# Four graph layers on one core: tiles of the next two slabs loaded between a slab's row pieces

### Which function is being tuned?

```python
A = adj + eye;  D = 1 / sqrt(sum(A, axis=1))          # layers 0 and 2
x = x + relu((A * D[:, None] * D[None, :]) @ (h @ W) + b)      # layer 0
x = x + hyperbolic(h, adj, weight, bias)               # layer 1: adj @ x_tangent inside
x = x + ((A * D[:, None] * D[None, :]) @ h) @ W.T + b  # layer 2
x = x + relu(adj @ (h @ W))                            # layer 3
# in each layer  h = max(layernorm(x), 0)
```

### Which lines change?

The upward sweep goes by phases. In phase r TensorE takes the tiles of slab r + 2 in columns 0 to r - 2, then the diagonal tile r - 1, then column r - 1 of the slabs r to r + 2. The phase's tiles are loaded alternately with the pieces of slab r, and the diagonal tile r ahead of the last two loads. Three slabs are so open at once: the row sums get a third bank (`o_ps`), and six slabs instead of four leave a part in layer 0 (`HELD`). The downward sweep of layer 0 takes its first tiles in another order. Some durations in the table of the plan change, too.

```diff
-HELD = 4
+HELD = 6
+AHEAD = 2
+SUM_BANKS = AHEAD + 1
+def phase(r):
+    far = min(r + AHEAD, SLABS)
+    early = [(far, c) for c in range(r - 1)] if far < SLABS else []
+    return early + [(r - 1, r - 1)] + [(i, r - 1) for i in range(r, min(far, LAST) + 1)]
+def first_loads():
+    steps = [("tile", 0, 0)] + [("piece", 0, k) for k in range(LAST)]
+    for r in range(1, SLABS):
+        tiles = [("tile", i, c) for i, c in phase(r) if i != c]
+        own = [("piece", r, k) for k in range(LAST - r)]
+        row = []
+        while own or tiles:
+            if own:
+                row.append(own.pop(0))
+            if tiles:
+                row.append(tiles.pop(0))
+        row.insert(max(0, len(row) - 2), ("tile", r, r))
+        steps += row
+    return steps
...
-    for i in range(SLABS):
-        for c in range(i - 1):
-            add(i, c, first(i), sums=True)
-        if i:
-            add(i - 1, i - 1, first(i - 1))
-            add(i, i - 1, first(i), sums=True)
-    for i, c in [(5, 6), (4, 5), (4, 6), (7, 7), (6, 7), (5, 7), (4, 7)]:
+    for r in range(1, SLABS):
+        for i, c in phase(r):
+            add(i, c, first(i), sums=i != c)
+    for i, c in [(4, 5), (3, 4), (3, 5), (7, 7), (6, 7), (5, 6), (5, 7), (4, 6), (4, 7), (3, 6), (3, 7)]:
         add(i, c, (0, "end"))
-    for i in (3, 2):
-        for c in range(LAST, i, -1):
-            add(i, c, (0, "end"))
+    for c in range(LAST, 2, -1):
+        add(2, c, (0, "end"))
...
+    loads = [("tile", tile_at(i, c, 0)) if step == "tile" else ("piece", i, c) for step, i, c in first_loads()]
...
-US = dict(hi=1.02, lo=1.2, stats0=2.1, ln0=2.0, h0=1.64, rows=2.1, eye=3.3, row_sum=0.9, deg=1.1, deg1=0.2, dpow=1.5, part=0.6,
-          sum=0.7, hT=0.6, times_w=2.1, m=2.1, dot=0.2, turn_h=1.2, hyp1=0.2, hyp1pow=1.7, hypm=0.2, hypmpow=1.7, hyp2=1.9, logs=0.4,
+US = dict(hi=1.02, lo=1.2, stats0=1.5, ln0=1.3, h0=1.64, rows=2.1, eye=1.8, row_sum=0.9, deg=1.0, deg1=0.2, dpow=1.5, part=0.6,
+          sum=0.7, hT=0.6, times_w=1.1, m=2.1, dot=0.2, turn_h=0.7, hyp1=0.2, hyp1pow=1.7, hypm=0.2, hypmpow=1.7, hyp2=1.9, logs=0.4,
...
-          tanh=1.5, stats=2.1, ln=2.2, h=1.7, send=0.1, turn=2.1, x=2.1, s_hi=0.65, s_lo=0.7)
+          tanh=1.5, stats=1.5, ln=1.8, h=1.7, send=0.1, turn=1.2, x=1.9, s_hi=0.65, s_lo=0.7)
...
-        row_ps = [m_ps[:, b, :] for b in range(2)]
+        row_ps = [m_ps[:, 0, :], m_ps[:, 1, :], o_ps[:].rearrange("p t f -> p (t f)")]
...
-                    if c == 0 and hh == 0 and i >= 3:
-                        pe.wait_ge(rows_summed, i - 2)
+                    if g == SUMMED[i][0] and hh == 0 and i > SUM_BANKS:
+                        pe.wait_ge(rows_summed, i - SUM_BANKS)
...
+                if p == 0:
+                    pe.wait_ge(rows_summed, LAST)
```

More of the change, by code:

```diff
@@ L118, in tile_at @@
     return next(g for g, t in enumerate(TILE_ORDER) if t[:2] == (i, c) and layer in [j for j, _ in t[2]])
+SUMMED = [[g for g, t in enumerate(TILE_ORDER) if t[0] == i and t[3]] for i in range(SLABS)]
 def piece_segments(i):
@@ L293, in plan @@
                     after.append(("part" if old[2] == "part" else "sum", *old[:2]))
-            if sums and i >= 2:
-                after.append(("row_sum", i - 2))
+            if sums and i > SUM_BANKS and g == SUMMED[i][0]:
+                after.append(("row_sum", i - SUM_BANKS))
             step("PE", at, ("unit", u), *after, us=JOB * len(jobs) + SUMS * sums)
@@ L308, in plan @@
             step("PE", 0, ("turn", layer, i), ("sum", layer, i), *([("x", *before_n)] if n and layer == 0 else []),
-                 *([("x", *two_back)] if two_back and layer else []), us=0.9 if layer == 1 else 2.1)
+                 *([("x", *two_back)] if two_back and layer else []), us=0.8 if layer == 1 else 1.2)
             if layer == 1:
@@ L314, in plan @@
                 step("ACT", 0, ("tanh", 1, i), ("post", 1, i))
-            step("DVE", 0, ("x", layer, i), ("tanh" if layer == 1 else "turn", layer, i), us=0.7 if layer == 3 else 2.1)
+            step("DVE", 0, ("x", layer, i), ("tanh" if layer == 1 else "turn", layer, i), us=0.7 if layer == 3 else 1.9)
             if layer == 3:
@@ L976, in _ @@
                         dve.wait_ge(rows_added, i + 1)
-                        dve.wait_ge(unit_used, 2 * tile_at(i, i - 1, 0) + 2)
-                        nc.vector.tensor_tensor(row_part[:], row_part[:], row_ps[i % 2], ALU.add).then_inc(rows_summed, 1)
+                        dve.wait_ge(unit_used, 2 * SUMMED[i][-1] + 2)
+                        nc.vector.tensor_tensor(row_part[:], row_part[:], row_ps[i % SUM_BANKS], ALU.add).then_inc(rows_summed, 1)
                     if i < LAST:
@@ L1053, in unit @@
                 if sums:
-                    if c == 0 and hh == 0 and i >= 3:
-                        pe.wait_ge(rows_summed, i - 2)
+                    if g == SUMMED[i][0] and hh == 0 and i > SUM_BANKS:
+                        pe.wait_ge(rows_summed, i - SUM_BANKS)
                     for t in range(2):
                         for part_of in (hs, ls):
-                            last = nc.tensor.matmul(row_ps[i % 2], mean_r[:], part_of[:, t * SLAB:(t + 1) * SLAB],
-                                                    start=c == 0 and hh == 0 and t == 0 and part_of is hs,
-                                                    stop=c == i - 1 and hh == 1 and t == 1 and part_of is ls)
+                            last = nc.tensor.matmul(row_ps[i % SUM_BANKS], mean_r[:], part_of[:, t * SLAB:(t + 1) * SLAB],
+                                                    start=g == SUMMED[i][0] and hh == 0 and t == 0 and part_of is hs,
+                                                    stop=g == SUMMED[i][-1] and hh == 1 and t == 1 and part_of is ls)
                 for layer, tag in jobs:
```

### What did one profiled run look like?

How to read it: one execution, slowest core, us unless ns; L and a number is a source line. 1 busy time by engine, 2 the same in 40 slices (tenths; PEclk the granted TensorE clock), 3 DMA queues, 4 the chain that set the end, 5 groups by cost and what they waited for, 6 DMA issues and landing times.

```text
span 946.8 us, 10930 instructions
## 1 busy us (share of the span) xinstructions
PE 834.0 (88%) x3680; PEld 678.7 (72%) x3680; DVE 697.9 (74%) x1315; ACT 623.0 (66%) x1038; POOL 158.5 (17%) x179
## 2 busy tenths in 40 slices
PE   0387999999866999988889999979599999999998
PEld 0266788887645878766668888858488888788886
DVE  5765777668899695888886566479946655698996
ACT  4779875556996675968866645477635544576774
POOL 3222211001320210202121112044300200000000
PEclk9998999999989999979999999999799999999999
DMA  9999997667434456766775555569365555599991
GB/s 373 422 422 421 421 394 273 236 237 283 178 134 178 178 216 216 294 242 239 267 293 189 217 197 200 215 236 354 115 243 193 206 196 205 193 378 349 388 383 42
DMA packets 34760, 246.54 MB, mean 260 GB/s; under 512 B 3856, under 2 KB 3984, under 8 KB 5136
## 3 DMA queue, kind: packets, MB, share of 16 engines
q1 hardware_dynamic: 33552, 243.74, 68.2%
q10 hardware_dynamic: 1152, 2.10, 0.6%
HBM read 243.73 MB, written 2.10 MB: 260 GB/s over the span
## 4 chain that ended last, share of the span: by engine, by line
PE 60%; DVE 15%; ACT 10%; DMA 8%; issue 4%; POOL 2%; ACTq 0%; SPq 0%; DVEq 0%; POOLq 0%
PE acc L1076 18%; PE acc L1079 18%; PE acc L1078 18%; DVE lo L757 7%; PE m_ps L1058 4%; DMA raw<-adj_rows 4%; DMA raw<-adj_tiles 4%; ACT hi L607 3%; ACT h L630 2%; DVE stats L761 1%; DVE relu_o L781 1%; ACT raw L614 1%; ACT s_hi L619 1%; DVE hyp L841 1%; POOL raw L1190 1%
## 5 line engine op out<-in xcount | busy, mean ns | idle before, releaser
L757 DVE TENSOR_TENSOR lo<-raw,hi 128x1024 fp32r<-128x1024 f32 x404 | 484.8, 1229 | 168.4 <-ACT hi L607 163.7
L607 ACT CAST hi<-raw 128x1024 fp32r<-128x1024 f32 x404 | 416.3, 1050 | 252.4 <-PE acc L1079 237.1
L1076 PE MATMUL acc<-hi,s_hi 128*128 128x512 f32 x1024 | 415.0, 405 | 63.6 <-DVE lo L757 51.4
L1079 PE MATMUL acc<-hi,s_lo 128*128 128x512 f32 x1024 | 407.8, 398 | 0.0
L1078 PE MATMUL acc<-lo,s_hi 128*128 128x512 f32 x1024 | 407.5, 398 | 0.0
L1076 PEld LDWEIGHTS acc<-hi,s_hi 128*128 128x128 f32 x1024 | 197.6, 193 | 117.6 <-DVE lo L757 65.0
L1079 PEld LDWEIGHTS acc<-hi,s_lo 128*128 128x128 f32 x1024 | 197.2, 193 | 42.9
L1078 PEld LDWEIGHTS acc<-lo,s_hi 128*128 128x128 f32 x1024 | 197.8, 193 | 40.2
L1190 POOL TENSOR_TENSOR raw<-raw,ident 128x128 f32<-128x128 f32 x64 | 47.8, 776 | 147.0 <-DMA raw<-adj_tiles 98.7
L630 ACT ACTIVATE h<-x,ln_bias,ln_scale 128x128 f32<-128x128 f32 x128 | 52.6, 483 | 28.9 <-POOL ln_bias L1171 27.9
L1169 POOL TENSOR_TENSOR ln_scale<-var_eps,minus_half 128x4 f32<-128x4 f32 x24 | 33.0, 1375 | 185.4 <-DVE minus_mean L771 185.4
(11 more groups left out here) (125 smaller groups left out, 506.7 us busy)
## 6 DMA issues: line engine op xcount, KB each, us to landing
raw<-adj_tiles SPq DMA_DIRECT2D x202, 1024.0 KB, 5.0
raw<-adj_rows SPq DMA_DIRECT2D x28, 1024.0 KB, 12.1
x<-x_rows SPq DMA_DIRECT2D x1, 2048.0 KB, 7.7
out_rows<-x ACTq DMA_DIRECT2D x8, 256.0 KB, 7.1
w<-weights SPq DMA_DIRECT2D x1, 256.0 KB, 7.9
bias<-biases SPq DMA_DIRECT2D x1, 192.0 KB, 8.0
```

The lines of the kernel that those rows point to most:

```text
L607: nc.scalar.copy(hi[:, u % SPLIT, :], raw[:, SLOT[n], hh * UNIT:(hh + 1) * UNIT]).then_inc(hi_ready, 1)
L757: nc.vector.tensor_tensor(lo[:, u % SPLIT, :], src, hi[:, u % SPLIT, :].bitcast(FP32), ALU.subtract).then_inc(lo_ready, 1)
L1076: nc.tensor.matmul(acc[bank][:], s_hi[layer % 2][:, j, :], a, start=run not in started, stop=False)
L1079: last = nc.tensor.matmul(acc[bank][:], s_lo[layer % 2][:, j, :], a, start=False, stop=ends)
```

### How long did it take before?

| | |
|---|---|
| time, median of 3 runs | 946.25 us (944.41 to 946.85) |
| profiled execution, its time | 948.58 us |
| profiled execution, span | 946.8 us |
| TensorE busy | 834.0 us, 88% of the span |
| VectorE busy | 697.9 us, 74% |
| ScalarE busy | 623.0 us, 66% |
| read from HBM | 243.73 MB |

### What happened to the run time?

Change in run time: -0.49%.

The kernel after took 940.96 us, median of 5 runs (939.07 to 941.7); the kernel before 944.47 us beside it (944.17 to 946.85). The ratio is 0.9951, 95% interval 0.9933 to 0.9968: 0.5% or about 4.6 us faster, where 11 us were forecast; the two medians alone lie 3.5 us apart. One later execution of the kernel before (1100 us) and two of the kernel after (2133 us) ran in a slower state and are left out of all times and ratios. The profiled executions lie further apart than that, 946.8 us before and 940.0 after in span.

The account below looks back on a forecast made before the run. Transfers were taken to set the pace first, TensorE afterwards. The sweep's sums ending near 199 instead of 215 gave 16 us, less 2 for low clock and 3 for static order: 11 us less, 935 us, 927 to 944 in 8 of 10 cases.

Parts of the forecast that it names:

- TensorE starves in the first slabs, later it sets the pace: Upward sweep: the full load queue sets the pace first, with no TensorE work before 40 us or from 70 to 75.
- the prediction's rival (late pieces hold `s` back): Upward sweep gains nothing as late pieces delay s_lo, and a shorter distance costs 5.5 us: 952 us; slower had 0.10.
- Waits of 7 and 3 us remain, after 56 and after 85 us: Sweep's first slabs in the new order: TensorE has tiles from 40 to 56, waits to 63, works to 85, waits 3.
- 2 of low clock: Upward sweep: 2 us taken off the 16 us gain for low clock after the remaining waits.
- Then runs through; the sums end near 199: Rest of the upward sweep: TensorE has no further wait after 85 us, and the sums end near 199 instead of 215.
- The walk: Upward sweep's new order stepped through at 2.5 us a load, 4.58 a tile, s some 9.5 us after a slab's last piece.
- About 28 us are lost to starving and low clock: Old upward sweep: 147 us of TensorE work took 175 from 40 us on, so about 28 us were lost.
- The new static order costs 3 us: All layers: changed estimates give four engines a new static order, for which 3 us are taken off the gain.
- The stage to layer 1 carries the gain on: Change to layer 1: it stays a wait on VectorE, 19.6 us, and is carried forward whole.
- The 5.5 us that the shorter distance from slab 4's last tile might have cost: Slab 4's last tile to first use of its new rows: 9 tiles instead of 11, costing 5.5 us in the slower case.

### Why was the prediction right in its direction and wrong in its size?

The change made the kernel faster because TensorE, which starved for loads in the first slabs of layer 0's upward sweep, got tiles of later slabs to work on: 48 more matmuls (272 instead of 224) were done between 40 and 110 us at the same DMA rate (421 and 422 GB/s), and the time lost in these slabs fell from 20.5 to 9.1 us. With the new table of estimated durations alone the kernel took 946.92 us, a ratio of 0.9994 to the kernel before, so the new order of tiles and loads, with the banks it needs, carries the whole gain. The gain was 4.6 us (ratio 0.9951) and not the 11 forecast, because the sweep ended 6.3 us earlier, not 16: the new order has a wait of its own at the sweep's end, for slab 6's `s`, that cost 4.7 us, and another 5.9 us that the forecast took for starving or left out are short losses that stay (2.2 us of half clock at the first tile, 3.7 us of degree matmuls).

The time that TensorE lost in the sweep, from its first tile to tile (7,6), can be read off the matmuls' start times: what lies between two half tiles beyond 1.37 us for the products and 0.92 us for the row sums. The last column is the kernel after with the tiles (7,3), (7,4) and (6,5) moved so that three tiles of work cover slab 6's `s`.

| us lost in the sweep | before | after | after, with the cover |
|---|---|---|---|
| half clock at the first tile | 2.2 | 2.2 | 2.7 |
| waits in the first slabs, with the half clock behind them | 20.5 | 9.1 | 9.8 |
| degree matmuls between busy units | 2.8 | 3.7 | 3.6 |
| slab 6's `s`: wait and half clock behind it | 0 | 4.7 | 0 |
| all (with small rests) | 25.6 | 19.7 | 16.5 |

- **TensorE starves in the first slabs, later it sets the pace.** Right. One row was misread: the 12.0 us wait for `s_lo`, on which the prediction's rival (late pieces hold `s` back) was built, is the one for slab 0 ahead of the first tile at 41.5 us. It is 12.3 us in the kernel after: the change doesn't touch it.
- **Waits of 7 and 3 us remain, after 56 and after 85 us.** Right in place and near in sum: 9.1 us are lost there, half clock included, where 10 of waits and 2 of low clock were forecast. The two sizes were not right: 4.1 us from 60 to 66 us and 4.8 from 85 to 94 us.
- **"Then runs through; the sums end near 199."** This step failed: the sums ended at 208.3 us, where the tile behind them started (214.6 in the kernel before). The walk gave each slab's `s` 9.5 us after its last *piece* and let TensorE run through once loads were no longer short. But `s` also waits for the slab's last tile, and in the new order slab 6's last tile (6,5) has only one tile (7,5), 4.6 us, behind it before (6,6) needs `s`, where the chain of row sum, degree, power, `s_hi` and `s_lo` takes 8.4 us. In the old order the six tiles (7,0) to (7,5) lay between (6,5) and the diagonal tile (6,6). The price was 4.7 us, 3.1 of waiting and the rest at half clock (3.1 and 2.8 in a second profile of the same kernel). With (7,3) moved back and (5,5) and (7,4) put beside (7,5) between (6,5) and (6,6), and nothing else changed but the loads that follow this order, the wait is gone and the kernel took 937.93 us, ratio 0.9904 to the kernel before, where the change as it is stands at 0.9951 and 0.9948 in two measurements that did not run beside it: about 4 us, the largest single part of what was missing.
- **"About 28 us are lost to starving and low clock."** Mis-sized by the same walk: 5 us of what the kernel before lost are no starving, the half clock at the first tile (2.2) and the degree matmuls (2.8), and they stay. The walk of the new order held neither of them (5.9 us there, as four degrees and not three fall between busy half tiles), nor that the first tile starts at 41.2 us and not at 40. So the 10 us of waits and 2 of low clock that were forecast became 19.7: 9.1 in the first slabs, 5.9 of first tile and degrees, 4.7 for slab 6's `s`. The walk's own terms, 40 us, 147 of work and 10 of waits, add up to 197, not 199.
- **The new static order costs 3 us.** Likely with the new tiles, but not shown clear of the noise. The order comes from the table of estimated durations. With the old table and the new tiles the ratio was 0.9925, with old table and cover 0.9859, against 0.9948 and 0.9904 with the new one: 2.2 and 4.3 us. The first difference lies well within its intervals, the second pair of intervals overlaps by 0.001. With the old tiles the new table cost nothing that the time shows (0.9994, at most 1.0014). The traces put the cost behind the sweep: from 210 to 500 us TensorE waits 37 to 39.5 us for `lo` in the profiles of the new tiles with the new table, with or without the cover, and 31 us with the old. Old table and cover together took 933.64 us, which is more than the whole gain forecast.
- **The stage to layer 1 carries the gain on.** Right on the whole: the waits for `lo` there are 18.1 us (19.6 in the kernel before), and tile (1,7), the first that needs layer 1's `s`, came 6.2 us earlier, as much as the sweep's end. The 5.5 us that the shorter distance from slab 4's last tile might have cost didn't come ((1,5) 7.1 us earlier). It did not go through whole everywhere: at tile (0,5) only 2.9 us were left (343.6 against 346.5 us), and 6.9 again at the program's last tile, all in the same two profiles.

The Trainium skill, in "PSUM — Partial Sum Buffer", section "Engine vs sequencer instructions", says that matmuls start and complete in program order; this trace agrees, since nothing starts in the 2.94 us ahead of (6,6) at 199.44 us, though the first `lo` of the next tile (7,6) was done at 197.45 and its row sums need no `s`.

The Trainium skill, in "TensorE: Matmul & The Clock Gate", section "Back-to-back issue gap", gives as the isolated gap from one matmul of N columns to the next N/1.2 ns cold and N/2.4 + 2.5 ns warm, for 512 columns 427 and 216 ns by estimate. The trace agrees at 1.2 GHz, with 428 ns after the gap; at 2.4 GHz it has 229 ns (1.37 us for six matmuls), 13 more than that estimate, and the measured figure holds.

### What carries over to other kernels?

When work is brought forward to fill a hole, it is taken from somewhere: look at what the moved work used to cover at its old place. Walk the new order to its end with each result's full chain of dependencies behind its last input, and count how much work of other kinds stands before its first use. Of the time that an engine seems to lose, count as gain only the waits that the new order removes: here the degree's short matmuls and the half clock at the first tile, 5.0 us before and 5.9 after, stayed.

### What was not expected of the hardware?

A wait of TensorE as short as 2.9 us was followed by half clock: the granted clock was 0.68 of full speed in the 4 us from 200 to 204 us, and the matmuls start 0.23 us apart ahead of the gap and 0.43 behind it. So the gap cost 4.7 us, half as much again as its length.

The length of a wait alone doesn't tell whether half clock follows. In the same execution half clock followed a wait of 1.4 us behind the short matmuls of a degree, that ended at 62.2 us (matmuls 0.43 us apart, granted clock 0.74 from 64 to 68 us), and in the second profile of the same kernel none followed a wait of 3.0 us that ended at 95.6 us (matmuls 0.23 us apart, granted clock 1.00 from 92 to 100 us). No run here shows what makes the difference.
